# Gated cross-attention block: attention's results kept transposed, sums inverted on 32 columns, normalised by GpSimd

**Profiler page.** How to read it: one execution, slowest core, us unless ns; L and a number is a source line. 1 busy time by engine, 2 the same in 40 slices (tenths; PEclk the granted TensorE clock), 3 DMA queues, 4 the chain that set the end, 5 groups by cost and what they waited for, 6 DMA issues and landing times. The chain is left out here.

```text
span 2725.4 us, 55065 instructions
## 1 busy us (share of the span) xinstructions
PE 2459.1 (90%) x20166; PEld 1489.8 (55%) x20166; DVE 1931.0 (71%) x3190; ACT 1576.3 (58%) x3345; POOL 468.7 (17%) x538
## 2 busy tenths in 40 slices
PE   5883899999999999999999999877489999999897
PEld 5773344444444444444444444366478887887776
DVE  5874888888888888888888888255243465554547
ACT  3441377777777777777777777633224443442443
POOL 1001110101010101010101010132340314413514
PEclk9997699999999999999999999876699999999998
DMA  6999756565656565656565653152123431421533
GB/s 210 404 373 264 99 83 100 75 100 71 101 70 94 78 93 71 101 71 101 71 93 78 94 71 54 28 166 87 62 76 93 133 95 68 142 76 63 169 107 101
DMA packets 164962, 305.70 MB, mean 112 GB/s; under 512 B 45607, under 2 KB 112334, under 8 KB 156366
## 3 DMA queue, kind: packets, MB, share of 16 engines
q1 hardware_dynamic: 152430, 268.79, 47.8%
q0 software_dynamic: 12288, 33.57, 4.0%
HBM read 165.13 MB, written 127.68 MB: 107 GB/s over the span
## 5 line engine op out<-in xcount | busy, mean ns | idle before, releaser
L683 ACT ACTIVATE at_P<-at_ST 128x512 f32<-128x512 f32 (+4 forms) x2176 | 1095.7, 559 | 408.3 <-PE at_ST L726 386.7
L637 DVE TENSOR_REDUCE at_part<-at_R 128x2 f32<-128x804 f32 x1024 | 975.9, 993 | 130.8 <-PE at_R L714 120.4
L741 PE MATMUL at_OP<-at_P,at_V 128*32 128x256 f32 x8192 | 644.4, 385 | 16.1 <-ACT at_O L691 12.9
L726 PE MATMUL at_ST<-at_Q,at_K 64*128 64x512 f32 (+4 forms) x2176 | 523.5, 455 | 5.5 <-ACT at_P L683 5.5
L714 PE MATMUL at_R<-at_K,at_Q 64*128 64x402 f32 x2048 | 421.4, 401 | 52.7 <-DMA at_Q<-at_zero 38.7
L726 PEld LDWEIGHTS at_ST<-at_Q,at_K 64*128 64x128 f32 (+1 forms) x2176 | 215.7, 181 | 333.3 <-ACT at_P L683 313.2
L714 PEld LDWEIGHTS at_R<-at_K,at_Q 64*128 64x128 f32 x2048 | 198.2, 188 | 228.9 <-issue 102.8
L741 PEld LDWEIGHTS at_OP<-at_P,at_V 128*32 128x32 f32 x8192 | 163.4, 108 | 264.4 <-ACT at_P L683 181.4
L616 POOL TENSOR_SCALAR_AFFINE_SELECT at_P<-at_P 128x512 f32<-128x512 f32 x128 | 81.4, 636 | 1097.1 <-ACT at_P L683 1097.1
L634 DVE TENSOR_REDUCE at_mx<-at_R 128x2 f32<-128x256 f32 (+3 forms) x256 | 209.7, 821 | 42.9 <-PE at_R L707 40.8
L1622 DVE TENSOR_TENSOR ex_ab<-ex_bank,ex_sg 128x256 f32<-128x256 f32 x148 | 62.8, 424 | 213.2 <-ACT ex_sg L1705 193.3
(11 more groups left out here) (233 smaller groups left out, 3798.4 us busy)
## 6 DMA issues: line engine op xcount, KB each, us to landing
at_K<-k_parts SPq DMA_DIRECT2D x192, 264.1 KB, 9.3
k_parts<-pj_kpart SPq DMA_DIRECT2D x32, 800.5 KB, 8.5
at_Q<-q_parts SPq DMA_DIRECT2D x384, 64.0 KB, 9.6
ex_xb<-sorted SPq DMA_DIRECT2D x148, 128.0 KB
expert_rows<-ex_rb SPq DMA_DIRECT2D x148, 128.0 KB
v_items<-pj_vbuf SPq DMA_DIRECT2D x32, 544.0 KB, 7.0
at_vraw<-v_items SPq DMA_DIRECT2D x32, 544.0 KB, 17.0
q_parts<-pj_qpart SPq DMA_DIRECT2D x32, 512.0 KB, 9.5
```

The lines of the kernel that those rows point to most:

```text
L637: dve.tensor_reduce(part[:, :, p, q, c], buf[:, :, 0:XC], AX.X, ALU.max).then_inc(s_drain, 1)
L683: act.activation(Pt[(NKT * n + s) % NP][0:rows, h, c0:T], ST[(NST * n + s * G + h) % NB][0:rows, c0:T], ACT.Exp, scale=SCALE).then_inc(s_e ...
L726: pe.matmul(ST[t % NB][0:rows, c0:T], K[n % NU][half, p, keys], Q[n % NU][half, kind, p, c0:T], start=True, stop=True).then_inc(s_st, 1)
L741: ins = pe.matmul(OP[32 * h:32 * h + 2 * D, at], V[n % 2][0:rows, key_tile(s), h, :], Pt[(NKT * n + s) % NP][0:rows, h, at], start=s in (0 ...
```

**Starting point.**

| what | value |
|---|---|
| median of 3 runs (lowest, highest) | 2726.24 us (2721.89, 2727.98) |
| profiled execution, its span | 2727.31 us, 2725.4 us |
| busy over the span: TensorE, VectorE, ScalarE, GpSimd | 90%, 71%, 58%, 17% |
| 207 to 1770 us (attention): TensorE, VectorE, ScalarE, GpSimd busy | 1465.61, 1285.21, 1132.59, 155.43 us of 1563 |
| the same stretch: granted clock, DMA share | 0.97, 0.59 |
| 1800 to 1940 us (mix): TensorE, VectorE busy, granted clock | 85.38, 58.00 us of 140, 0.65 |
| mix: ScalarE waits for the transposes of y, VectorE waits for ScalarE's copy of them | 18.2, 34.2 us |
| start of the last instructions on `O` less that of the first | 1761.1 - 348.0 us |
| store of an item's result (`y_rows`), issue to landing | 12.7 us median, 128 KB |
| GpSimd: copy of 1088 columns, sum of two of 256 columns | 1.09, 0.73 us |

**Reference program.**

```python
B, T, C, H, D = 8, 512, 256, 16, 16          # cross input: 8 x 1601 x 128
q, k, v = (_heads(x @ W + b) for W, b in ((Wq, bq), (Wk, bk), (Wv, bv)))
att = where(causal, einsum('bhqd,bhkd->bhqk', q, k) * scale, -inf)
y = einsum('bhqk,bhkd->bhqd', softmax(att), v)
attc = einsum('bhqd,bhkd->bhqk', qc, kc) * scale
y = y + einsum('bhqk,bhkd->bhqd', softmax(attc), vc)
y = y.transpose(0, 2, 1, 3).reshape(B, T, C)
xattn = y @ Wp + bp
x = x + tanh(g_xattn) * xattn                # of layernorm(x)
x = x + tanh(g_ffn) * moe_ffn(layernorm(x))  # two layers, 6 experts, top 2, plus shared experts
```

**Change tried.**

`O` of both kinds stays transposed, so the two OUT events of an item and their eight transposes are gone. The DMA queue gathers the four sum rows of an item into 32 columns (`DC`), VectorE inverts them in a new event RCP, placed after the MAX tiles of half 0 of key tile 7 of the next item, one DMA writes the inverses to DRAM and another reads them back spread over the 32 partitions of each head (`RD`). GpSimd multiplies and adds, and the store keeps columns. ScalarE's copies of `OP` now also wait for GpSimd's product of the item before. Mix loads columns, splits them at once and transposes nothing; its `xt` has two buffers.

```diff
-                    if (s, half) == (1, 0) and n:
-                        ev.append(("OUT", n - 1, SELF))
                     if (s, half) == (2, 1):
                         ev.append(("SHIFT", n, SELF))
-                    if (s, half) == (CTXT + 1, 0):
-                        ev.append(("OUT", n, CROSS))
+                    if (s, half) == (7, 0) and n:
+                        ev.append(("RCP", n - 1))
...
+                def sums(n):
+                    sp.wait_ge(s_oe, 2 * (n + 1))
+                    if n >= 1:
+                        sp.wait_ge(s_ri, n)
+                    for h in range(G):
+                        sp.dma_start(DC[32 * h:32 * h + 32, :], O[32 * h + D:32 * h + D + 1, :, :]).then_inc(s_dc, 16)
+                def reciprocals(n):
+                    sp.wait_ge(s_ri, n + 1)
+                    sp.dma_start(RC[n], RI[:, :]).then_inc(s_rc, 16)
+                    sp.wait_ge(s_rc, 16 * (n + 1))
+                    if n >= 1:
+                        sp.wait_ge(s_ym, n)
+                    sp.dma_start(RD[:, :, :], RC[n].rearrange("(h o j) c -> h o (j c)", h=G, o=1).to_broadcast([G, 32, 2 * T])
+                                 ).then_inc(s_rd, 16)
...
                     shift_rows(n, SELF)
                     if n >= 1:
-                        store(n - 1)
+                        sums(n - 1)
+                        reciprocals(n - 1)
                     if n + 1 < NI:
                         shift_rows(n + 1, CROSS)
+                    if n >= 1:
+                        store(n - 1)
...
+                def output(n):
+                    pool.wait_ge(s_rd, 16 * (n + 1))
+                    pool.tensor_tensor(yk[:, :, :], O[:, :, :], RD[:, :, :], ALU.mult).then_inc(s_ym, 1)
+                    pool.wait_ge(s_ym, n + 1)
+                    if n >= 2:
+                        pool.wait_ge(s_yst[n % 2], 16 * (n // 2))
+                    pool.tensor_tensor(yT[n % 2][:, :], yk[:, 0, :], yk[:, 1, :], ALU.add).then_inc(s_ya, 1)
                 for n in range(NI):
                     if n + 1 < NI:
                         values(n + 1)
+                    if n >= 1:
+                        output(n - 1)
                     for s in range(CTXT, NKT):
...
-                def output(n, kind, buf):
...
+                def invert(n):
+                    dve.wait_ge(s_dc, 16 * G * (n + 1))
                     if n >= 1:
+                        dve.wait_ge(s_rc, 16 * n)
+                    dve.reciprocal(RI[:, :], DC[:, :]).then_inc(s_ri, 1)
...
                         act.wait_ge(s_av, av_done[e[1:3]])
+                        if e[1] >= 1:
+                            act.wait_ge(s_ym, e[1])
+                        act.activation(O[:, kind_of(e[2]), :], OP[:, :], ACT.Copy).then_inc(s_oe, 1)
...
-                        for q in range(QT):
-                            ins = pe.transpose(buf[:, 0, q * P:(q + 1) * P], O[e[2]][:, q * P:(q + 1) * P], idf[:, :])
... stage_mix
-                        for c in range(KC):
-                            for t in range(QT):
-                                ins = pe.transpose(tp[:, c, t * P:(t + 1) * P], y[b % 2][:, t, c * P:(c + 1) * P], idf[:, :])
-                        ins.then_inc(s_T, 1)
```

More of the change, by code:

```diff
@@ L400, in _, with stage_attend @@
                 body(B - 1, False)
-def stage_attend(nc, a, QS, KS, VS, YS, XS, XR, idf, idm, mqm):
+def stage_attend(nc, a, QS, KS, VS, YT, RC, XS, XR, idf, idm, mqm):
     with ExitStack() as ctx:
@@ L422, in stage_attend @@
         sh = [r_.sb(f"sh{k}", [G * QT, 2, P], F32R) for k in range(2)]
[L423 to L426, removed]
+        O = r_.sb("O", [P, 2, T])
+        DC, RD = r_.sb("DC", [P, 32]), r_.sb("RD", [P, 2, T])
+        RI = r_.sb("RI", [P, 32])
+        yk, yT = r_.sb("yk", [P, 2, T]), [r_.sb(f"yT{u}", [P, T]) for u in range(2)]
         ST = [r_.ps(f"ST{i}", [P, T]) for i in range(NB)]
@@ L435, in stage_attend @@
         s_xs, s_xr, s_one = r_.sem("xs"), r_.sem("xr"), r_.sem("one")
-        (s_cst, s_v, s_st, s_ex, s_msk, s_av, s_fill, s_drain, s_oe, s_ya, s_pm, s_sr, s_rc) = (
-            r_.sem(n) for n in ("cst", "v", "st", "ex", "msk", "av", "fill", "drain", "oe", "ya", "pm", "sr", "rc"))
+        (s_cst, s_v, s_st, s_ex, s_msk, s_av, s_fill, s_drain, s_oe, s_ya, s_pm, s_sr, s_ri) = (
+            r_.sem(n) for n in ("cst", "v", "st", "ex", "msk", "av", "fill", "drain", "oe", "ya", "pm", "sr", "ri"))
+        s_dc, s_rc, s_rd, s_ym = (r_.sem(n) for n in ("dc", "rc", "rd", "ym"))
         SELF, CROSS = 0, 1
@@ L504, in stage_attend @@
             events += item_events(n)
-        events += [("AV", NI - 1, LAST, halves(LAST)[-1]), ("OUT", NI - 1, SELF)]
+        events += [("AV", NI - 1, LAST, halves(LAST)[-1]), ("RCP", NI - 1)]
         av_done = {}
@@ L509, in stage_attend @@
                 av_done["all"] = av_done[e[1:3]] = av_done.get("all", 0) + 1
-        slot = {e: k for k, e in enumerate(x for x in events if x[0] in ("MAX", "SHIFT", "OUT"))}
+        slot = {e: k for k, e in enumerate(x for x in events if x[0] in ("MAX", "SHIFT"))}
         with nc.Block() as block:
@@ L547, in shift_rows @@
                                          sh[kind][2 * QT * h:2 * QT * (h + 1), r].bitcast(F32)).then_inc(s_shd[kind], 16)
+                def sums(n):
[12 more added lines that the diff above has]
+                                 ).then_inc(s_rd, 16)
                 def store(n):
                     sp.wait_ge(s_ya, n + 1)
-                    sp.dma_start(YS[n // NG, :, :, n % NG * GC:(n % NG + 1) * GC], ysum[n % 2][:, :, :]).then_inc(s_yst[n % 2], 16)
+                    sp.dma_start(YT[n], yT[n % 2][:, :]).then_inc(s_yst[n % 2], 16)
                 load(0)
@@ L577, in _ @@
                     if n >= 1:
-                        store(n - 1)
+                        sums(n - 1)
+                        reciprocals(n - 1)
                     if n + 1 < NI:
                         shift_rows(n + 1, CROSS)
+                    if n >= 1:
+                        store(n - 1)
+                sums(NI - 1)
+                reciprocals(NI - 1)
                 store(NI - 1)
@@ L617, in _ @@
                                            pattern=[[0, G], [1, P]], channel_multiplier=-1).then_inc(s_msk, 1)
[L618 to L623, removed]
+                output(NI - 1)
             @block.vector
@@ L651, in shift_parts @@
                                              ).then_inc(s_drain, 1)
-                def output(n, kind, buf):
-                    t = buf[:, 0, :].rearrange("p (q h e) -> p q h e", q=QT, h=G)
-                    dve.reciprocal(den[:, kind], t[:, :, :, D]).then_inc(s_rc, 1)
-                    dve.wait_ge(s_rc, 2 * n + (2 if kind == SELF else 1))
+                def invert(n):
+                    dve.wait_ge(s_dc, 16 * G * (n + 1))
                     if n >= 1:
[L658 to L662, removed]
+                        dve.wait_ge(s_rc, 16 * n)
+                    dve.reciprocal(RI[:, :], DC[:, :]).then_inc(s_ri, 1)
                 for e in events:
+                    if e[0] == "RCP":
+                        invert(e[1])
                     if e not in slot:
@@ L670, in _ @@
                         reduce_tile(n, e[2], k, R[k % 2])
-                    elif e[0] == "SHIFT":
+                    else:
                         shift_parts(n, e[2], k, R[k % 2])
-                    else:
-                        output(n, e[2], R[k % 2])
             @block.scalar
@@ L690, in _ @@
                         act.wait_ge(s_av, av_done[e[1:3]])
-                        act.activation(O[kind_of(e[2])][:, :], OP[:, :], ACT.Copy).then_inc(s_oe, 1)
+                        if e[1] >= 1:
+                            act.wait_ge(s_ym, e[1])
+                        act.activation(O[:, kind_of(e[2]), :], OP[:, :], ACT.Copy).then_inc(s_oe, 1)
             @block.tensor
@@ L754, in _ @@
                         continue
+                    if e[0] == "RCP":
+                        continue
                     k = slot[e]
@@ L768, in _ @@
                         ins = pe.transpose(buf[0:G * QT, 0, 0:P], mx[:, e[2]].rearrange("p h r q -> p (h r q)"), idf[:, :])
-                    else:
-                        pe.wait_ge(s_oe, 2 * n + (1 if e[2] == CROSS else 2))
-                        for q in range(QT):
-                            ins = pe.transpose(buf[:, 0, q * P:(q + 1) * P], O[e[2]][:, q * P:(q + 1) * P], idf[:, :])
                     ins.then_inc(s_fill, 1)
@@ L929, in positions, with stage_mix @@
         ins.then_inc(s_gate, 1)
-def stage_mix(nc, a, YS, X1S, XS, XR, w, BR, SEL, R, tg, idf):
+def stage_mix(nc, a, YT, X1S, XS, XR, w, BR, SEL, R, tg, idf):
     with ExitStack() as ctx:
@@ L941, in stage_mix @@
         bp = r_.sb("bp", [P, C])
-        y = [r_.sb(f"y{u}", [P, QT, C]) for u in range(2)]
+        y = [r_.sb(f"y{u}", [P, KC, T]) for u in range(2)]
         x1 = [r_.sb(f"x1{u}", [P, QT, C]) for u in range(2)]
@@ L953, in stage_mix @@
```

(53 more changed lines are left out.)

**Effect.** The edit cost 6.4% of the run time.

The kernel after takes 2899.14 us (median of 8 runs, 2894.07 to 2903.06) against 2724.51 us before (8 runs): a ratio of 1.0638, 95% interval 1.0626 to 1.0650. It is 175 us slower.

What follows compares the result with a forecast made beforehand. It took TensorE (busy 1465.61 of 1563 us in attention) and, through the cross tiles, VectorE as both full. Wait 84 less 54 in attention and 10 in mix made about 20 us slower: 2744 us, range 2666 to 2815.

Steps and rivals of the forecast that it cites:

- the term for the wait: In attention, VectorE waits mid-stretch for the gather DMA, TensorE behind it: about 2.7 us an item, 84 us slower.
- it stands about 3 us: At the inversion, VectorE arrives at 1015 us and the gather lands near 1018, so VectorE stands about 3 us.
- The gain: In attention, transposes taken from TensorE and VectorE, less the inversion, plus hand-over idle: about 1.7 us an item, 54 us.
- Mix: In mix, transposes that ScalarE waits 18.2 us for go away: 10 us counted as gained.
- It should just fit: Write, spread, product and sum after the inversion need about 12 us, with about 14 before the self tiles' masks.
- The other side: Small gathers pass the loads or land as the queue drains; VectorE hardly waits, 64 us gained: 2665 us; faster 0.38.

**Why the prediction was wrong.**

The forecast was 2744 us, slower by about 20 (range 2666 to 2815); measured were 2899. It had the right side, the right mechanism and the right place, but the term for the wait, 84 us, was less than half of the 202.6 us that the waits cost.

**The main cause of the outcome** is that VectorE stands, in the middle of the stretch in which it and TensorE are both full, for a gather that lands behind the loads: 158.7 us in 30 waits in the profile. TensorE stops with it, and in the item shown its granted clock is then 0.50, half of full speed, for some 6 us. With that wait alone taken away (VectorE inverts constants), all traffic and all work left in, the kernel took 2769.5 us instead of 2899.1. With the gathers issued earlier, on GpSimd's queue, and the product moved to where nothing waits for it (with a second buffer for `O`), it took 2701.7 us, 24 below the kernel before.

**The step that failed: "it stands about 3 us", "about 2.7 us an item, 84 us".** The forecast put VectorE's arrival at the inversion at 1015 us and the landing of the gather at 1018, in the trace before, where the loads ahead of it begin at 990.5:

```profile
990.46 0.33 SPq L527 DMA_DIRECT2D at_K<-k_parts  x1
```

The arrival was placed rightly: 24.5 us after the loads begin by the forecast, 24.3 measured (1041.45 less 1017.12). The landing was not: 27.5 us was forecast, 29.8 measured (1046.91 less 1017.12). The forecast read it from the moment at which the DMA engines go idle, 1017.0, and added one microsecond. It quoted the better number and did not use it: the row store, issued at that place in the queue at 1006.4, took 12.7 us to land (median). The gather takes 12.2, and it is four DMAs issued one after the other over 2.5 us, so the last one counts. 1006.4, plus the 1.9 us to the last issue, plus 12.2 to 12.7, is 1020.5 to 1021.0: a wait of 5.5 to 6 us. Measured were 5.3 on average and 5.46 in the item shown.

**A term that was missing: the clock.** In the item shown the granted clock after the stop is 0.50 for some 6 us, and matmuls that take 0.34 and 0.64 us take 0.70 and 1.08; over attention it is 0.94 on average. Attention took 1567.3 us with the waits and 1364.7 us with none (the kernel of 2701.7 us); 158.7 of these 202.6 us are VectorE's wait, so about 44 us, 1.5 us an item, are what came with it, worked out by subtraction. TensorE's own rows divide the same 202.6 us otherwise: the same 13553 matmuls are busy 65.6 us longer (1396.0 us against 1330.4), and for 137.0 us more it stands. The Trainium skill, "TensorE: Matmul & The Clock Gate", section "HAM oscillation — how this bites in real kernels", describes a kernel whose waits for DMAs return it to the lower clock in every tile; the trace agrees, with 0.50 after the stop of 5 us shown.

**The gain: right.** Forecast were 54 us in attention; in that same kernel, with no wait for the gather or the product left inside it, attention took 47.3 us less than before (1364.7 against 1412.0), 1.5 us an item instead of 1.7; 43.9 us of it is time for which TensorE is no longer busy (1330.4 against 1374.3).

**Mix: wrong, and small.** 10 us were counted and 1.1 came: mix and what follows take 958.6 us against 959.7. The transposes that went were waited for, but other waits grew: ScalarE's for the normalisation is 59.3 us after, 35.2 before, and TensorE's for a load of weights 40.5 us, 3.2 before. That these took up the gain is not shown by a run. And the end of attention, which the forecast left out, cost 14.3 us: the chain of gather, inversion, write, read-back and product of the last item has nothing beside it (5.7 us from the last copy to the first load of mix before, 20.0 after).

**"It should just fit": true only because of the wait.** This was said of the chain behind the inversion, which has to end before GpSimd's masks. It took 13 us from the inversion to the sum, as forecast (12), and in the change the masks come in time, since VectorE's wait delays them too. Without the wait it does not fit: with constants inverted, ScalarE waited 35.0 us for products, 22 times, and with the inversion two key tiles later it waited 66.1 us, 27 times, and the kernel took 2870.6 us.

**The other side: near.** The forecast named 2665 us if VectorE hardly waits. The kernel in which neither VectorE nor anything behind it waits took 2701.7; there the end of attention cost 25.3 us that the forecast left out, mix and what follows gave 2.4 us instead of 10, and attention 47.3 instead of 54: together 40 us, and 37 lie between.

**What to carry to other kernels.**

When an engine in the full stretch is to wait for a small DMA, take the landing from a DMA of the same place in the order of issue, from the issue of the last of a group, not from the transfer's size and not from the moment at which the engines go idle. What brought it in time here was an issue 5 us after the bulk loads began instead of 15, on another queue; the time from issue to landing was no shorter there (13.0 us against 12.2), and early issue on the same queue was not tried. And price a stop of TensorE above its length: here 65.6 us of longer matmuls came with 137.0 us of standing. Last, check the steps behind a wait again once the wait is mended: the product was in time only because everything else was held up too.

**What the runs showed that was not expected.**

A gather of 4 KB took 1.6 to 1.7 us at its quickest and 11.7 to 14.0 us (median of a run) beside the loads: 11.7 and 12.2 on the queue of the loads, 13.0 to 14.0 on GpSimd's own queue. The Trainium skill, "DMA: Bandwidth & Descriptors", section "Issuing engines are not separate DMA queues", says that DMAs "will ultimately run on the same 16 DMA engines and interleave with each other, regardless of the engine that started them"; the 13.0 us agree.

With the gathers issued 15 us after the loads began, VectorE was released about 3 us after the DMA share had fallen to 0.01 (before 1044, inversion at 1046.91); what passes in that time no run here shows.

The length of the stretch at half clock does not follow the length of the stop: about 6 us after a stop of 5 us in the change, but 16 us after a stop of 3.1 us in the kernel with the later inversion, though TensorE was busy in the records through most of it. In the next item of that kernel it was less than 4 us after a stop of 2.8 us (0.50 from 1096 to 1098, 0.68 to 1100, 1.00 from there). What sets its length no run here shows.
